# Loading the first half of the query weights at the start of the kernel, into another buffer

## The edit

The load of the first half of wq (`emit_wdma(0)`) moves from step 12 of the pipeline to step 2, and waits for nothing. It goes to a new buffer `qsb`, which lies in the lower half of the memory of `KT` (bytes 4096 to 12287 of each partition). The first quarter of the projections reads `qsb` instead of `wsb[0]`. The third load, the first half of wk, now goes to `wsb[0]` as its first user and takes over the wait for tile 11. The groups of the first half of K wait for the last `Weff` add and for the end of the first half of Q, because they overwrite `qsb`.

```diff
+    qsb = at("qsb", [NP, ECH, 512], F16, o_KT + 4096)
...
         def emit_wdma(idx):
             src3 = wsrc[idx].rearrange("(ec p) o -> p ec o", p=NP)
             half = idx % 2
+            dst = wsb[idx % 2]
             if idx == 0:
-                ww = [("sDVE", a_apply[11])]
+                ww = []
+                dst = qsb
             elif idx == 1:
                 ww = [("sPE", p_tp[NTT - 1])]
+            elif idx == 2:
+                ww = [("sPE", p_wdone[0]), ("sDVE", a_apply[11])]
             else:
                 ww = [("sPE", p_wdone[idx - 2])]
-            c_w[idx] = dma("sync", wsb[idx % 2][:], src3[:, :, half * 512:(half + 1) * 512],
+            c_w[idx] = dma("sync", dst[:], src3[:, :, half * 512:(half + 1) * 512],
                            waits=ww, sem=f"sW{idx % 2}")
 
         for t in range(NTT + 3):
...
             if 2 <= t <= 5:
                 mk_wT(t - 2)
+            if t == 2:
+                emit_wdma(0)
             if t == 12:
                 dma("sync", D2[0:64, :], disha_d,
                     waits=[("sDVE", a_apply[9])], sem="sD2")
                 c_d2b[0] = dma("sync", D2[64:128, :], disha_d, sem="sD2")
-                emit_wdma(0)
...
+                        wt_src = qsb if widx == 0 else wsb[wpar]
                         for ec in range(ECH):
-                            mms.append(lambda g, ps, first, last, w=wpar, ec_=ec, o_=ocl, t_=tc4:
-                                       g.matmul(ps, wsb[w][:, ec_, o_ * NP:(o_ + 1) * NP],
+                            mms.append(lambda g, ps, first, last, w=wt_src, ec_=ec, o_=ocl, t_=tc4:
+                                       g.matmul(ps, w[:, ec_, o_ * NP:(o_ + 1) * NP],
...
+                        if pi == 1 and half == 0:
+                            ew.append(("sDVE", v_weff[ECH - 1]))
+                            ew.append(("sPE", p_wdone[0]))
```

## The computation

```python
# per core: x [2048, 1024] f16; H = 16 heads of D = 64
xn = layernorm(x)                                   # no scale, no shift
q  = (xn @ wq.T + bq) * D**-0.5
k  = xn @ wk.T + bk
v  = xn @ wv.T + bv
s  = softmax(q k^T + causal mask) v  @ wo.T + bo    # 16 heads
g  = silu(xn @ weight.T + pooled(xn) @ disha)       # pooled: sum over 16 groups of 64
out = x + s * g
```

## Baseline

| | |
|---|---|
| median of 3 runs | 795.73 us (794.9 to 796.06) |
| profiled execution | 796.45 us, span of its slowest core 794.9 us |
| spans of the 8 cores | 786.6 to 794.9 us |
| mean granted TensorE clock of the cores | 0.890 to 0.899 |
| PE busy | 650.4 us (82%) |
| DVE busy | 251.7 us (32%) |
| ACT busy | 342.1 us (43%) |
| from 0 to 52 us: PE, DVE, ACT busy | 19.40, 36.25, 12.42 us |
| from 52 to 62 us: PE, DVE, ACT busy | 1.94, 0.70, 0.50 us |
| from 110 to 193 us: PE busy | 83.00 us |

### Its profile

How to read it: one execution, slowest core, us unless ns; L and a number is a source line. 1 busy time by engine, 2 the same in 40 slices (tenths; PEclk the granted TensorE clock), 3 DMA queues, 4 the chain that set the end, 5 groups by cost and what they waited for, 6 DMA issues and landing times.

```text
span 794.9 us, 8782 instructions; the slowest of 8 cores (786.6 to 794.9 us)
## 1 busy us (share of the span) xinstructions
PE 650.4 (82%) x2784; PEld 238.0 (30%) x2784; DVE 251.7 (32%) x372; ACT 342.1 (43%) x387; POOL 103.4 (13%) x164
## 2 busy tenths in 40 slices
PE   0544999999999999665888868998878999888674
PEld 0433444444333444211122211332211223222121
DVE  5856644444333000123332242222114222101153
ACT  0322000000000333654467754887974788888400
POOL 0000000000000000541123311221310122211101
PEclk9999999999999999755589975999985999999867
DMA  6241420221000000400111110211102011000112
GB/s 195 88 108 37 136 54 1 54 53 42 12 1 1 0 1 0 120 22 20 37 50 35 44 50 21 59 48 41 34 16 52 20 34 47 34 7 8 29 52 92
DMA packets 25696, 34.86 MB, mean 44 GB/s; under 512 B 4898, under 2 KB 19362, under 8 KB 25652
## 3 DMA queue, kind: packets, MB, share of 16 engines
q1 hardware_dynamic: 23092, 25.91, 12.4%
q0 software_dynamic: 2560, 8.39, 2.8%
HBM read 21.63 MB, written 8.39 MB: 38 GB/s over the span
## 4 chain that ended last, share of the span: by engine, by line
PE 69%; DVE 16%; DMA 5%; issue 5%; ACT 3%; SPq 2%; DVEq 1%; POOL 0%; ACTq 0%; POOLq 0%
PE PS L345 13%; PE PS L682 12%; PE PS L643 11%; PE PS L686 8%; PE PS L370 7%; PE PS L394 7%; PE Q L505 6%; DVE OddB L577 3%; DVE OddA L575 3%; ACT PT L656 3%; DVE L L611 2%; PE Q L462 2%; DVE xn L233 2%; DMA xin<-x 1%; DMA L<-OddB 1%
## 5 line engine op out<-in xcount | busy, mean ns | idle before, releaser
L656 ACT ACTIVATE PT<-PS,neg 128x1024 f16<-128x1024 f32 (+1 forms) x320 | 301.2, 987 | 125.4 <-PE PS L647 121.5
L682 PE MATMUL PS<-PT,Vp 128*65 128x512 f16 (+1 forms) x320 | 133.0, 416 | 41.1 <-DVE OddB L577 41.1
L665 POOL TENSOR_TENSOR PT<-PT,tri 128x256 f16<-128x256 f16 x128 | 86.1, 680 | 618.0 <-ACT PT L656 614.6
L643 PE MATMUL PS<-QT,KT 64*128 64x512 f16 (+1 forms) x320 | 125.1, 392 | 11.6 <-ACT PT L656 9.1
L686 PE MATMUL PS<-PT,Vp 128*65 128x512 f16 (+1 forms) x320 | 127.2, 398 | 0.0
L647 PE MATMUL PS<-QT,KT 64*128 64x512 f16 (+1 forms) x320 | 126.0, 395 | 0.0
L345 PE MATMUL PS<-xnT,wsb 128*128 128x512 f16 x512 | 112.6, 383 | 0.6 <-DVE QT L355 0.6
L575 DVE CAST OddA<-PS 65x512 f16<-65x512 f32 x32 | 22.0, 687 | 245.7 <-PE PS L686 202.9
L505 PE MATMUL Q<-woT,AttnOT 128*128 128x512 f16 x256 | 77.7, 403 | 4.5 <-DVE AttnOT L471 3.8
L400 ACT ACT_TABLE_LOAD x1 | 1.3, 1283 | 182.4 <-PE PS L394 182.4
L643 PEld LDWEIGHTS PS<-QT,KT 64*128 64x128 f16 x320 | 30.1, 94 | 147.4 <-issue 147.3
(11 more groups left out here) (39 smaller groups left out, 356.0 us busy)
## 6 DMA issues: line engine op xcount, KB each, us to landing
out<-esb POOLq DMA_DIRECT2D x32, 256.0 KB, 2.7
xin<-x SPq DMA_DIRECT2D x16, 256.0 KB, 5.2
wbig<-wT SPq DMA_DIRECT2D x8, 512.0 KB, 6.9
QT<-x SPq DMA_DIRECT2D x32, 128.0 KB, 3.1
wsb<-wqT SPq DMA_DIRECT2D x2, 1024.0 KB, 8.7
wsb<-wkT SPq DMA_DIRECT2D x2, 1024.0 KB, 7.6
wsb<-wvT SPq DMA_DIRECT2D x2, 1024.0 KB, 7.5
woT<-woT SPq DMA_DIRECT2D x1, 2048.0 KB, 10.6
```

Source lines behind the costliest of these rows:

```text
L643: g.matmul(PS6[:, 2 * par_ + 0, o:o + n], KT[0:64, p_, sb2:sb2 + NP], QT[0:64, p_, t + o:t + 512], start=True, stop=True),
L656: g.activation(PT[sl_][:, :, o:o + n], PS6[:, 2 * par_:2 * par_ + 2, o:o + n], AF.Exp, bias=neg2[:]), waits=we, inc="sACT")
L665: g.tensor_tensor(PT[sl_][:, :, o:o + NP], PT[sl_][:, :, o:o + NP], t, ALU.mult),
L682: S.emit("tensor", lambda g: g.matmul(psO(0, 65, 0, o, o + n), Vp[:, s_, (2 * p_) * 65:(2 * p_) * 65 + 65], PT[sl_][:, 0, o:o + n], start= ...
```

## Expected

The prediction took VectorE to set the path in a loop over sixteen tiles, broken once by the wait for tile 13. With no cost in the opening, 795.7 - 9.2 = 786.5 us, range 783.5 to 789.5.

## Timing with the edit

Run time went down by 1.1%.

| | before | after |
|---|---|---|
| median | 796.43 us (10 runs) | 788.05 us (9 runs) |
| ratio to before | | 0.9889 (95% interval 0.9875 to 0.9902) |
| span of the slowest core in the profiled execution | 794.9 us | 787.0 us |
| VectorE's wait for tile 13, the 8 cores | 7.05 to 10.01 us, median 9.17 | none on 7 cores, 0.44 us on one |
| first score matmul of attention, median of the cores | 318.07 us | 308.72 us |

The kernel became 1.1% faster, 8.8 us by the ratio. One run before and two after were in a slower state of the chip, at over 810 us, which the ratio leaves out.

What follows compares the result with a forecast made beforehand.

Steps and rivals of the forecast that it cites:

- The wait of 9.3 us: In the sixteen-tile loop, VectorE idles 9.30 us for tile 13, until 61.52; the change was to remove 9.2 us.
- a hold: In SyncE's queue, tile 13 sits behind a weight load awaiting tile 11's apply: issued at 52.74 us, about 46.7 after.
- a transfer: At tile 13's load, a 1 MB query-weight load goes first; its share of the 9.30 us idle was not given separately.
- That the tile would come in time: Tile 13, behind the disha loads, lands at 50.5 to 52 us; VectorE wants it at 52.2; up to 1 us at risk.
- That the whole gain reaches the end: After the last tile, Weff adds, late weight loads, query drains and PE's run all move forward by 9.2 us.
- That the opening pays nothing: In the opening burst, tile 3 lands at 15.3 us instead of about 12; VectorE wants it at 18.15, so nothing is paid.
- The price of the megabyte: In the opening burst, 1 MB more takes 3.3 us at 306 to 327 GB/s.
- The way to the other side: Starved tiles 3 to 6 and attention's lower granted clock give back over 9 us: 798 us; chance of slower 0.03.

## Afterwards

### Why the prediction was right

**The main cause.** The kernel became 8.8 us faster (ratio 0.9889, interval 0.9875 to 0.9902) because the load of token tile 13 no longer stands behind the first query-weight load in SyncE's list. There it had been held until the apply of tile 11 and then queued behind 1 MB, and VectorE stood idle for it, 9.17 us in the median of the cores. With the kernel before changed in that order alone, with the old buffer and the old wait of the weight load, VectorE's wait was gone on seven cores and 0.19 us on the eighth, and the time was the same as with the whole change (ratio 0.9896, interval 0.9864 to 0.9929). The new buffer serves to make the early start legal, and the early start gave nothing that this order didn't give.

**The wait of 9.3 us, taken apart.** The prediction named a hold (the tile is issued late) and a transfer (1 MB goes first) and counted them as one. On the slowest core VectorE wanted the tile at 52.22 us, and it was issued at 52.74, 0.5 us later. A lone tile took 3.3 us from issue to use, when only the hold was put back. The tile behind 1 MB took 8.8 us (52.74 to 61.52), which leaves 5.5 us of the 9.3 for the megabyte. A second reading gives somewhat less: with the weight load back in front of tile 13 but without its wait, the tile landed 8.7 to 10.4 us after its issue, and 4.5 to 5.8 us in the changed kernel, where the same disha loads stand ahead of it and the megabyte doesn't (medians 9.5 and 4.9). With only the hold put back into the changed kernel the cores waited 3.16 us in the median and the ratio to the kernel before was 0.9943, with only the transfer put back 4.74 us and 0.9949. Removing either part alone would thus have brought about half of the gain. The Trainium skill ("DMA: Bandwidth & Descriptors", section "Queues, rings and completion order") says that each DMA engine takes descriptors in ring order. The trace agrees as far as it shows this: the same quarter of a megabyte took 3.3 us alone and 8.8 us behind the weights.

**That the tile would come in time.** The prediction put it at 50.5 to 52 us, with VectorE wanting it at 52.2 and up to 1 us at risk. It landed at 51.2 on the slowest core and at 51.2 to 52.3 on all eight, 4.5 to 5.8 us after its issue, and so in the late half of the forecast or just past it. It was in time on seven cores, and one waited 0.44 us. The room was thus 1 us or less, as the prediction had it.

**That the whole gain reaches the end.** The prediction followed VectorE's order through the `Weff` adds and their late loads to the first drain of the query groups, and had them all move together. They did: the last late load began at 71.17 instead of 80.48 us, PE's unbroken run at 80.02 instead of 89.64, and attention at a median of 308.72 instead of 318.07 us, 9.35 us earlier. From there each core took 468.4 to 478.3 us after the change and 468.5 to 476.6 before (span less the start of its first score matmul). The median time came out 1.5 us above the 786.5 forecast, inside the range of 783.5 to 789.5. Part of that lies in the start: the forecast began from 795.7 us, and the kernel before read 796.43 in the later runs; the ratio applied to 795.7 gives 786.9. What is left is smaller than the spread of the cores in attention, and no run assigns it.

**That the opening pays nothing.** This step was wrong, though little came of it. The prediction summed the bytes moved, had tile 3 on hand at about 12 us before and 15.3 after, and found 2.8 us of room before VectorE wants it at 18.1. The price of the megabyte was right: 3.3 us forecast, 2.9 to 3.6 measured, core by core. The start was wrong: tile 3 landed at 14.1 to 14.9 us already in the kernel before, and at 17.2 to 18.5 in the changed one. About 1 us of that is in the sum itself: the loads issued up to and with tile 3 (four tiles, one `wbig` quarter of 512 KB, the constants) are 1.7 MB, and the slices of the earlier trace rows reach 1.7 MB at 13.0 us, not at 12. The rest lies in what such slices leave out: they say when bytes moved, not whose, nor when a transfer is complete. Three cores of eight waited for tile 3, up to 0.85 us, and a second megabyte loaded in the same place found no room at all: waits of 2.98 to 4.83 us on all eight cores, and a ratio of 0.9921. That the first megabyte cost next to nothing was therefore luck in part: of the 2.8 us reckoned, 0.2 to 0.7 were left on five cores, and nothing on three. The Trainium skill ("DMA: Bandwidth & Descriptors", section "Rules for kernel authors") advises to issue a transfer early and to wait for it late. Here that holds only as long as the tiles behind it have room: the first megabyte just about fitted, the second did not.

**The way to the other side.** The prediction held that the kernel could also become slower, at 798 us, if the early tiles came several microseconds late and attention's granted clock fell for longer. Neither came. The opening cost at most 1.1 us, on one core, and from 320 to 770 us, which is attention, the granted clock was 0.81 to 0.84 on the cores against 0.81 to 0.83 before.

### What to carry to other kernels

When an engine waits once in an otherwise regular load loop, look in the issuing queue at what stands just ahead of that load: a transfer with a wait of its own holds back everything behind it, and a large one then goes first as well. Moving it behind the urgent loads costs no memory and was worth as much here as giving it a buffer and an early start. Before moving a large load to the front, find the first small load behind it and how much room its user has, from landing times and not from bytes moved.

### What the runs showed of the hardware that was not expected

The issue itself can take long. The load of tile 3 took 0.43 us to issue in the kernel before, 0.58 to 0.86 us on the eight cores with one extra megabyte ahead of it, and 4.90 to 6.34 us with two (from 8.30 to 14.64 us on one core). SyncE stood in that one instruction, and the `wbig` load behind it was issued at 14.68 us, where the slowest core of the changed kernel issued it at 8.24. What SyncE waits for in that time, no trace here shows.

The cores do not share one timing of such a wait: in one execution of the kernel before, one core waited 7.05 us for tile 13 and another 10.01.
